# Casting layer 1's weights to bf16 during layer 0's attention instead of in layer 1's first chunk

## The chip, the cores and the metric

The kernel runs as one program on all 8 cores of one Trainium2 chip. Each core computes one of the 8 sequences of the batch, with nothing exchanged between cores. The metric is the device time in microseconds of the slowest core.

## The reference, cut to what matters

A sequence has 2048 tokens of 1024 features. Two layers follow each other:

```
# layer 0
xn = layernorm(x)
s = latent_attention(xn)            # 16 heads, causal, 64 content + 32 rope dims
g = silu(moe(xn))                   # 8 experts, top 2, and a shared one; hidden size 2048
x1 = x + s * g
# layer 1
xn = layernorm(x1)
h = relu(xn @ W1 + b1)              # 1024 -> 4096
g = silu(h @ W2 + b2)               # 4096 -> 1024
xt = layernorm(xn)
K = mix(xt, mk) @ Wk.T; V = mix(xt, mv) @ Wv.T; R = sigmoid(mix(xt, mr) @ Wr.T)
S = scan(S * decay + K)             # over the tokens
s = xn + (R * ((S * first + K) * V)) @ Wo.T
out = x1 + s * g
```

`mix` blends each token with the one ahead of it. All weights of layer 1 come as f32; the kernel multiplies in bf16.

## The kernel before

Five instruction queues are written by hand: SY (SyncE), TE (TensorE), V (VectorE), S (ScalarE) and G (GpSimd, POOL in the profile). Each queue runs in order, and a `wait` blocks everything behind it on that queue. A DMA that changes the type is issued on G. Every operation goes through one helper, so all rows of the profile carry line 133; operations are told apart by the names of their tiles.

Layer 0 (`build_l0`) runs in this order: layer norm and gating, the nine experts, projections, attention, and the update `x1 = x + s*g` in four groups of 512 tokens.

Attention goes over eight pairs of heads, `hp` 0 to 7. A head's inner loop goes over 16 key tiles of 128 tokens: TE computes scores, S takes the exponential into one of three `expT` buffers, G multiplies the diagonal block by a mask, TE multiplies by `vT`. Between these pieces, the list `nxt` of tasks prepares the next pair: its first task issues weight loads on G (`kdw`, `vdw`, `qdw`; ahead of them `krw`, `krwp`, `qrw`, `qrwp` at every second pair), the following ones are TE's projections with these weights. At the start of a head, `emit_norm` normalises the head before it, in four groups of 512 tokens: S makes a row (`row_a`), TE broadcasts it, S makes `wsb`, V multiplies into one of two `ao_sb` buffers (it first waits until the store that last read this buffer has landed), and G stores it to `aout` in DRAM.

The update's results for the last two groups, `x1t`, are stored to DRAM by G; the first two (`x1c`) also stay in SBUF, where layer 1 takes them. The tokens of the last stores are returned as the entry barrier of layer 1.

Layer 1 (`build_l1`) goes over four chunks of 512 tokens. Each uses the same 96 weight tiles of 128x8x128 (256 KB in bf16): 32 of W1, 8 each of Wk, Wv, Wr and Wo, 32 of W2. `wtile` brings them, in this order, into six `pool` buffers. In chunk 0 a tile is loaded on G from f32 with a cast, and SY then stores it as bf16 to `wl1` in DRAM; the buffer is free once TE has used it and the store has landed. In chunks 1 to 3 SY loads the bf16 tile from `wl1`. The layer norm of chunk ci+1 (`ln_head`, `mix_head`) stands between Wo and W2 of chunk ci, and that of chunk 0 directly behind the update. x1 of chunks 2 and 3 is reloaded from DRAM by G (`x1c<-x`).

In `build_l1` the barrier is waited for by V ahead of the first mix and by S ahead of the first W1 eviction.

Of the kernel before, what the change touches and what calls it, by code (L numbers as in the profile page):

```python
# [348 lines left out]
    return tk  # L349


def build_l0(P, t, aps, x_in_ap, x1_out_ap, sems, dram):
    V, S, TE, G, SY = (P.on("vector"), P.on("scalar"), P.on("tensor"),
                       P.on("gpsimd"), P.on("sync"))
    toks = P.toks
# [16 lines left out]
    for qg in range(NQG):  # L372
# [10 lines left out]
        for kc in range(8):  # L383
# [6 lines left out]
            tk = V.tensor_mul(scr[:], scr[:], t.bc_b[:, 0:QG]).then_inc(sems["v"], 1)  # L390
# [13 lines left out]
        tk = V.tensor_copy(t.logits[:, sl], t.pb[4][0:8, 0:QG]).then_inc(sems["v"], 1)  # L404
# [15 lines left out]
        tk = V.tensor_copy(t.lb_tok[:, 0:32], t.pb[5][:, 0:32]).then_inc(sems["v"], 1)  # L420
# [4 lines left out]
        tk = V.memset(t.junk[:], 0.0).then_inc(sems["v"], 1)  # L425
# [4 lines left out]
        tk = V.memset(t.junk[:], 0.0).then_inc(sems["v"], 1)  # L430
# [4 lines left out]
        tk = V.memset(t.junk[:], 0.0).then_inc(sems["v"], 1)  # L435
# [3 lines left out]
        tk = V.memset(t.junk[:], 0.0).then_inc(sems["v"], 1)  # L439
# [4 lines left out]
        tk = V.memset(t.junk[:], 0.0).then_inc(sems["v"], 1)  # L444
# [4 lines left out]
        for i in range(4):  # L449
# [5 lines left out]
            tk = V.tensor_copy(t.mask_fm[:, qg * QG + i * 128:qg * QG + (i + 1) * 128],  # L455
                               t.pb[5][0:8, 0:128]).then_inc(sems["v"], 1)
# [13 lines left out]
    for e in range(9):  # L470
        tk_wd = None
        if e < 8:
            for qg in range(NQG):
# [8 lines left out]
                tk = V.tensor_copy(t.cbc[qg][:], t.pb[6][:, 0:QG]).then_inc(sems["v"], 1)  # L482
# [98 lines left out]
    for qg in range(NQG):  # L581
        sl = slice(qg * QG, (qg + 1) * QG)
        for oc in range(2):
            b = oc
# [4 lines left out]
            tk = mh.then_inc(sems["t"], 1)  # L589
# [6 lines left out]
        for oc in range(4):  # L596
            b = 2 + oc % 2
# [335 lines left out]
        task()  # L933
    for task in pair_tasks(0):
        task()
    for hp in range(8):
        nxt = []
        if hp < 7:
            if hp % 2 == 1:
                nxt += rope_tasks(hp // 2 + 1)  # L940
            nxt += pair_tasks(hp + 1)
        for hl in range(2):
            tk_av = flash_head(hp * 2 + hl, nxt)
        for task in nxt:
            task()
        toks[("pairfree", hp % 2)] = tk_av
        toks[("pairwfree", hp % 2)] = tk_av
        toks[("packfree", hp % 3)] = tk_av
        if hp == 7:
            for E_ in (SY, G):  # L950
                E_.wait(pair_toks[("prod", 7)])
                E_.wait(pair_toks.get(("prods", 7)))
                E_.wait(pair_toks[("vT", 7)])
                E_.wait(pair_toks.get(("vTs", 7)))
                E_.wait(quad_toks[("ropec", 3, False)])
                E_.wait(quad_toks[("ropec", 3, True)])
                E_.wait(toks[("vTfree", 0)])
            tk_wo = P.dma(G, "wo", t.wo_sb[:], aps["wo"])
            tk_xt0 = P.dma(SY, "xt0", t.xtile[0][:], x_in_ap[:, :, 0:QG])
            SY.waits(moe_acc_toks)  # L960
            tk_cb0 = P.dma(SY, "cb0", t.ctile[0][:], dram["comb"][:, :, 0:QG])
# [13 lines left out]
    for tt in range(NQG):  # L975
# [13 lines left out]
        for oc in range(8):  # L989
            b = oc % 2  # L990
# [28 lines left out]
    return [toks[("x1out", 0)], toks[("x1out", 1)]]  # L1019


def build_l1(P, t, aps, x1_in_ap, out_ap, sems, entry_bar=None, wl1=None):
    V, S, TE, G, SY = (P.on("vector"), P.on("scalar"), P.on("tensor"),
                       P.on("gpsimd"), P.on("sync"))
    toks = P.toks
# [3 lines left out]
    def x1load(ci):  # L1029
        if ci >= NTC:  # L1030
            return
        b = ci % 2
        if ci < 2:
            if entry_bar is not None:
                x1tok[ci] = toks[("x1add", ci)]
            else:
                SY.wait(toks.get(("x1free", b)))
                x1tok[ci] = P.dma(SY, f"x1c{b}", t.x1cb[b][:],
                                  x1_in_ap[:, :, ci * TC:(ci + 1) * TC])
        else:  # L1040
            G.wait(toks.get(("x1free", b)))
            x1tok[ci] = P.dma(G, f"x1g{b}", t.x1cb[b][:],
                              x1_in_ap[:, :, ci * TC:(ci + 1) * TC])
    x1load(0)
    x1load(1)
    pool_i = [0]

    def wtile(src_ap):
        i = pool_i[0]
        b = i % NPOOL  # L1050
        pool_i[0] += 1
        ser = i % 96
        chunk = i // 96
        G.wait(toks.get(("poolfree", b)))
        G.wait(toks.get(("poolwb", b)))
        SY.wait(toks.get(("poolfree", b)))
        SY.wait(toks.get(("poolwb", b)))
        if wl1 is None:
            tk = P.dma(G, f"wt{b}", t.pool[b][:], src_ap)
        elif chunk == 0:  # L1060
            tk = P.dma(G, f"wt{b}", t.pool[b][:], src_ap)
            SY.wait(tk)
            tkw = P.dma(SY, f"wls{b}", wl1[ser], t.pool[b][:])
            toks[("wl1w", ser)] = tkw
            toks[("poolwb", b)] = tkw
        else:
            SY.wait(toks[("wl1w", ser)])
            tk = P.dma(SY, f"wth{b}", t.pool[b][:], wl1[ser])
        return b, tk
# [60 lines left out]
    def mix_head(ci):  # L1130
        tk_xnb, tk_bc3 = heads[ci]
        dif = t.dif2[ci % 2]
        V.wait(tk_bc3); V.wait(tk_xnb); V.wait(tk_vecs)
        V.wait(toks.get(("xt1free",)))
        for kc in range(8):
            V.tensor_mul(t.xt1[:, kc, :], t.xnc[:, kc, :], t.bc_c[:, 0:TC])
        tk = V.memset(t.junk[:], 0.0).then_inc(sems["v"], 1)
        V.wait(tk)
        for kc in range(8):
            V.tensor_scalar(t.xt1[:, kc, :], t.xt1[:, kc, :],  # L1140
                            t.l1vecs[:, LNW, kc:kc + 1], t.l1vecs[:, LNB, kc:kc + 1],
                            ALU.mult, ALU.add)
        tk_xt1 = V.memset(t.junk[:], 0.0).then_inc(sems["v"], 1)
        V.wait(tk_xt1); V.wait(cxtok[0])
        for kc in range(8):
            V.tensor_sub(dif[:, kc, 1:TC], t.xt1[:, kc, 1:TC], t.xt1[:, kc, 0:TC - 1])
            V.tensor_sub(dif[:, kc, 0:1], t.xt1[:, kc, 0:1], t.carry_x[:, kc:kc + 1])
        tk_dif = V.memset(t.junk[:], 0.0).then_inc(sems["v"], 1)
        V.wait(tk_dif)
        V.wait(toks.get(("mixfree", "mix0")))  # L1150
        if ci == 0 and entry_bar is not None:
            V.waits(entry_bar)
        for kc in range(8):
            V.scalar_tensor_tensor(t.mix0[:, kc, 1:TC], dif[:, kc, 1:TC],
                                   t.l1vecs[:, MIXK, kc:kc + 1],
                                   t.xt1[:, kc, 0:TC - 1], ALU.mult, ALU.add)
            V.scalar_tensor_tensor(t.mix0[:, kc, 0:1], dif[:, kc, 0:1],
                                   t.l1vecs[:, MIXK, kc:kc + 1],
                                   t.carry_x[:, kc:kc + 1], ALU.mult, ALU.add)
        tk_mixk = V.memset(t.junk[:], 0.0).then_inc(sems["v"], 1)  # L1160
        mheads[ci] = (tk_xt1, tk_dif, tk_mixk)
# [3 lines left out]
    for ci in range(NTC):  # L1165
# [1 line left out]
        xc = t.x1cb[bi]  # L1167
        sl = slice(ci * TC, (ci + 1) * TC)
        tk_xnb, tk_bc3 = heads[ci]
        if ci == 0 and entry_bar is not None:  # L1170
            S.waits(entry_bar)
        TE.wait(tk_xnb)
        for oc in range(32):
            wb, tk_w = wtile(aps["w1"][oc])
# [372 lines left out]
def build_program_fused(packed, const):  # L1547
    nc = bass.Bass("TRN2", target_bir_lowering=False)
    x_in = nc.dram_tensor("x", [128, 8, T], F32, kind="ExternalInput").ap()
    out = nc.dram_tensor("out", [128, 8, T], F32, kind="ExternalOutput").ap()  # L1550
    need = list(dict.fromkeys(L0_INPUTS + L1_INPUTS))
    aps = declare_inputs(nc, packed, const, need)
    dram = {
        "xspill": nc.dram_tensor("xspill", [128, 8, T], F32, kind="Internal").ap(),
        "comb": nc.dram_tensor("comb", [128, 8, T], F32, kind="Internal").ap(),
        "aout": nc.dram_tensor("aout", [128, 8, T], BF16, kind="Internal").ap(),
        "x1": nc.dram_tensor("x1", [128, 8, T], F32, kind="Internal").ap(),
        "wl1": nc.dram_tensor("wl1", [96, 128, 8, 128], BF16, kind="Internal").ap(),
    }
    lay = Bump()  # L1560
    t = NS()
    alloc_shared(nc, lay, t)
    base0 = lay.mark()
    alloc_l0(nc, lay, t)
    l0_peak = lay.pos
    rL1 = Bump()
    rL1.pos = base0
    alloc_l1(nc, rL1, t)
    lay.pos = max(l0_peak, rL1.pos)
    t.pb = [nc.alloc_psum_tensor(f"pb{i}", [128, QG], F32) for i in range(8)]  # L1570
    t.pav = {qg: t.pb[4 + qg] for qg in range(NQG)}
    P = Prog(nc)
    sems = mk_sems(P)
    x1_toks = build_l0(P, t, aps, x_in, dram["x1"], sems, dram)
    out_toks = build_l1(P, t, aps, dram["x1"], out, sems, entry_bar=x1_toks,
                        wl1=dram["wl1"])
    P.on("sync").waits(out_toks)
    with nc.Block() as block:
        P.finalize(block)
    return nc  # L1580
# [24 lines left out]
```

## Time and profile before

| what | value |
|---|---|
| median of 5 runs | 5993.09 us (5991.4 to 6492.11) |
| the profiled execution | 5994.4 us |
| its span on the slowest core (core 2) | 5992.7 us |
| spans of the 8 cores | 5957.3 to 5992.7 us |
| PE, DVE, ACT, POOL busy | 84%, 32%, 19%, 11% |
| mean granted TensorE clock | 0.856 |
| bytes moved by DMA | 383.01 MB |

Busy shares are means over the whole span. The slices of the page split it into 40 pieces of 150 us: a digit is the busy tenth of the engine in that slice, PEclk the clock that was granted to TensorE. Expert work ends near 3376 us, attention near 4826 us, the update at 4931 us; layer 1 takes the rest.

### The profile page before, as it was taken

Reading aid. Unit: us, or ns where it says so; the run is one execution under the profiler, and the core shown is the slowest. Engines: PE = TensorE matmul, PEld = TensorE weight load, DVE = VectorE, ACT = ScalarE, POOL = GpSimd, SP = SyncE. Lnnn points to the kernel's source line nnn. Section 1 sums busy time; section 2 is a strip of 40 time slices with the busy share of each in tenths; the row PEclk is TensorE's granted clock in tenths of the full one; section 3 lists DMA queues with packets and bytes.
Section 4 is the critical chain, followed back from the end, with each engine's and each line's share of the span. In section 5 each row is a group of like instructions: output and inputs, shape, how many; then the busy total and the mean of one; then the engine's idle time right before and its main releaser. Section 6 shows DMA issues by size and latency. Waiting matters only on the chain.

```text
span 5992.7 us, 65309 instructions; the slowest of 8 cores (5957.3 to 5992.7 us)
## 1 busy us (share of the span) xinstructions
PE 5026.1 (84%) x19928; PEld 2001.3 (33%) x19928; DVE 1913.1 (32%) x3119; ACT 1111.3 (19%) x1862; POOL 677.2 (11%) x1122
## 2 busy tenths in 40 slices
PE   3699999999999999999999757777777756777786
PEld 0144444444444444444444311112121122233233
DVE  2442333324232332423212261313131033543433
ACT  1110101101010110101011013333434421121210
POOL 1101011010201101020111101111111101100000
PEclk8799999999999999999999875657565578888898
DMA  2222335262534526253352400000000168744343
GB/s 57 43 39 67 64 49 79 38 93 39 70 58 52 79 38 89 39 76 54 52 76 41 62 2 9 8 9 4 6 11 6 32 186 174 157 142 121 90 141 102
DMA packets 182999, 383.01 MB, mean 64 GB/s; under 512 B 20105, under 2 KB 28426, under 8 KB 181266
## 3 DMA queue, kind: packets, MB, share of 16 engines
q0 software_dynamic: 109536, 248.04, 26.9%
q1 hardware_dynamic: 73138, 130.79, 7.5%
q8 instruction: 185, 3.03, 0.2%
q14 instruction: 140, 1.15, 0.1%
HBM read 404.44 MB, written 121.63 MB: 88 GB/s over the span
## 4 chain that ended last, share of the span: by engine, by line
PE 75%; DMA 8%; DVE 6%; issue 6%; ACT 4%; SPq 1%; POOL 0%; ACTq 0%; DVEq 0%; POOLq 0%
PE pb L133 75%; DMA wu_sb<-wu 3%; ACT expT L133 1%; DMA wl<-pool 1%; DMA pool<-w 1%; DVE mix L133 1%; DMA pool<-wl 1%; DVE xn_f L133 1%; DVE dif L133 1%; DMA atile<-aout 1%; ACT wsb L133 1%; SPq L133 1%; DVE Ss L133 1%; ACT row_a L133 1%; DVE qpk L133 0%
## 5 line engine op out<-in xcount | busy, mean ns | idle before, releaser
L133 PE MATMUL pb<-xn,wg_sb 128*128 128x512 bf16 x4608 | 1105.7, 383 | 41.2 <-DMA wu_sb<-wu 41.2
L133 PE MATMUL pb<-xn,wu_sb 128*128 128x512 bf16 x4608 | 1092.6, 380 | 0.0
L133 PE MATMUL pb<-hprime,wd_sb 128*128 128x512 bf16 x4608 | 996.0, 379 | 0.0
L133 ACT ACTIVATE sg<-pb 128x512 f32<-128x512 f32 x576 | 343.9, 597 | 2654.8 <-PE pb L133 2654.8
L133 DVE TENSOR_TENSOR sg<-sg,pb 128x512 f32<-128x512 f32 x512 | 352.1, 688 | 1062.3 <-PE pb L133 1062.3
L133 PEld LDWEIGHTS pb<-xn,wg_sb 128*128 128x128 bf16 x4608 | 452.9, 99 | 607.7 <-issue 75.5
L133 PEld LDWEIGHTS pb<-xn,wu_sb 128*128 128x128 bf16 x4608 | 452.4, 98 | 549.6 <-issue 10.5
L133 PEld LDWEIGHTS pb<-hprime,wd_sb 128*128 128x128 bf16 x4608 | 450.9, 98 | 543.7
L133 ACT ACTIVATE expT<-pb,neg 128x512 bf16<-128x512 f32 (+3 forms) x640 | 399.2, 624 | 600.6 <-PE pb L133 578.5
L133 DVE COPY eo<-pb 128x512 f32<-128x512 f32 x288 | 199.1, 691 | 789.7 <-PE pb L133 789.7
L133 PE MATMUL pb<-qpk,kpk 128*128 128x512 bf16 (+3 forms) x640 | 309.2, 483 | 128.5 <-ACT expT L133 45.6
L133 PE MATMUL pb<-expT,vT 128*65 128x512 bf16 (+3 forms) x640 | 316.3, 494 | 96.6 <-PE pb L133 2.6
L133 DVE TENSOR_TENSOR hprime<-sg,cbc 128x512 bf16<-128x512 f32 x512 | 354.4, 692 | 53.4
L133 POOL DMA_DIRECT2D comb<-eo x288 | 237.5, 825 | 1011.9 <-DVE eo L133 962.6
L133 PE MATMUL pb<-xnb_c,pool 128*128 128x512 bf16 x1024 | 241.1, 397 | 63.7 <-ACT gt L133 23.8
L133 POOL DMA_DIRECT2D wg_sb<-wg x144 | 81.7, 567 | 1717.8 <-PE pb L133 1704.1
L133 PE MATMUL pb<-h,pool 128*128 128x512 bf16 x1024 | 232.7, 389 | 16.0 <-DMA pool<-w 11.3
L133 PE MATMUL pb<-mix,pool 128*128 128x512 bf16 x768 | 189.3, 411 | 64.8 <-DVE junk L133 59.9
L133 POOL TENSOR_TENSOR expT<-expT,mask 128x128 bf16<-128x128 bf16 x256 | 114.4, 447 | 1037.0 <-ACT expT L133 1025.0
L133 PE MATMUL pb<-row_a,ones_row 1*64 1x512 f32 (+1 forms) x144 | 137.2, 1053 | 103.7 <-ACT row_a L133 96.8
L133 PEld LDWEIGHTS pb<-qpk,kpk 128*128 128x128 bf16 x640 | 65.7, 103 | 398.4 <-issue 398.4
L133 PEld LDWEIGHTS pb<-expT,vT 128*65 128x65 bf16 x640 | 79.9, 125 | 324.2 <-issue 324.2
(158 smaller groups left out, 2780.2 us busy)
## 6 DMA issues: line engine op xcount, KB each, us to landing
comb<-eo POOLq DMA_DIRECT2D x288, 256.0 KB, 4.1
pool<-wl SPq DMA_DIRECT2D x288, 256.0 KB, 2.7
wg_sb<-wg POOLq DMA_DIRECT2D x144, 256.0 KB, 3.9
wu_sb<-wu POOLq DMA_DIRECT2D x144, 256.0 KB, 4.8
wd_sb<-wd POOLq DMA_DIRECT2D x9, 4096.0 KB, 36.0
wl<-pool SPq DMA_DIRECT2D x96, 256.0 KB, 6.6
pool<-w POOLq DMA_DIRECT2D x64, 256.0 KB, 7.4
x<-x SPq DMA_DIRECT2D x4, 2048.0 KB, 31.7
```

What stands on the lines that cost most here:

```text
L133: inst = getattr(eng, name)(*a, **k)
```

## The change

Three things change.

- At the end of each of the first six head pairs, 16 DMAs are put into G's queue. Each copies one weight tile of layer 1 from its f32 input to `wl1` in DRAM, with the cast to bf16. They go round six semaphores, and each waits until the copy six before it has landed.
- In layer 1 the tiles of chunk 0 are loaded like those of the others: by SY, from `wl1`. The loads with a cast on G and the stores to `wl1` are gone.
- The entry barrier of layer 1 is waited for by all five queues ahead of everything in layer 1 except the reuse of the x1 tokens, in place of the two later waits.

```
+    wcv_last = [None] * 6
     for hp in range(8):
...
         toks[("packfree", hp % 3)] = tk_av
+        if wl1_pre is not None and hp < 6:
+            srcs, wl1_ap = wl1_pre
+            for j in range(16):
+                ser = hp * 16 + j
+                st = ser % 6
+                G.wait(wcv_last[st])
+                wcv_last[st] = P.dma(G, f"wc{st}", wl1_ap[ser], srcs[ser])
+                toks[("wl1w", ser)] = wcv_last[st]
...
+    if entry_bar is not None:
+        for E_ in (V, S, TE, G, SY):
+            E_.waits(entry_bar)
     x1load(0)
     x1load(1)
...
         if wl1 is None:
             tk = P.dma(G, f"wt{b}", t.pool[b][:], src_ap)
+        elif pre_wl1:
+            SY.wait(toks[("wl1w", ser)])
+            tk = P.dma(SY, f"wth{b}", t.pool[b][:], wl1[ser])
         elif chunk == 0:
...
-        if ci == 0 and entry_bar is not None:
-            V.waits(entry_bar)
...
-        if ci == 0 and entry_bar is not None:
-            S.waits(entry_bar)
...
+    wsrcs = ([aps["w1"][oc] for oc in range(32)]
+             + [aps["wk"][oc] for oc in range(8)]
+             + [aps["wv"][oc] for oc in range(8)]
+             + [aps["wr"][oc] for oc in range(8)]
+             + [aps["wo1"][oc] for oc in range(8)]
+             + [aps["w2"][ic] for ic in range(32)])
+    x1_toks = build_l0(P, t, aps, x_in, dram["x1"], sems, dram,
+                       wl1_pre=(wsrcs, dram["wl1"]))
     out_toks = build_l1(P, t, aps, dram["x1"], out, sems, entry_bar=x1_toks,
-                        wl1=dram["wl1"])
+                        wl1=dram["wl1"], pre_wl1=True)
```

## Rows read from the trace of the kernel before

**Rows 1.** The page, busy tenths in 40 slices and the granted clock.
```profile
PE   3699999999999999999999757777777756777786
PEclk8799999999999999999999875657565578888898
```

**Rows 2.** Windows from the first W1 to the last K matmul, chunks 0 and 3.
```profile
core 2: us, PE busy (x) PEld busy (x) DVE busy (x) ACT busy (x) POOL busy (x), PEclk, DMA share, GB/s
4970.20:5066.70 96.50, 80.51 (x320) 32.20 (x320) 25.28 (x59) 21.99 (x32) 20.43 (x38) 0.90 0.94 188
...
5761.10:5833.70 72.60, 71.58 (x320) 31.49 (x320) 11.03 (x16) 24.06 (x35) 0.86 (x1) 0.97 0.58 169
```

**Rows 3.** Waits of PE in 4970 to 5067 us: total, times, longest.
```profile
PE pb L133 <- DMA pool<-w: 10.8, 5, 3.5
PE pb L133 <- DMA pool<-wk: 3.7, 3, 2.3
```

**Rows 4.** Windows from Wo's end to W2's end, chunks 0 and 1.
```profile
5144.80:5246.30 101.50, 75.05 (x278) 27.63 (x278) 37.68 (x81) 11.46 (x17) 14.48 (x27) 0.85 0.77 163
5411.00:5497.00 86.00, 71.36 (x278) 28.34 (x278) 37.68 (x81) 11.46 (x17) 0.00 (x0) 0.84 0.36 99
```

**Rows 5.** Windows at the boundary from pair 3 to pair 4, and behind it.
```profile
4189.00:4208.30 19.30, 10.36 (x13) 1.70 (x14) 3.42 (x5) 7.08 (x12) 4.20 (x8) 0.50 0.12 20
4208.30:4236.00 27.70, 21.01 (x60) 6.23 (x60) 11.51 (x21) 11.93 (x20) 2.13 (x5) 0.81 0.04 5
```

**Rows 6.** Timeline of the same boundary: start, duration, operation, idle before and releaser.
```profile
4188.57 0.43 POOL L133 TENSOR_TENSOR expT<-expT,mask 128x128 bf16<-128x128 bf16 x1 [0.92 <-ACT expT L133]
...
4200.00 0.68 DVE L133 TENSOR_TENSOR ao_sb<-pav_sb,wsb 64x512 bf16<-64x512 f32 x1 [3.02 <-ACT wsb L133]
...
4205.84 0.57 POOL L133 DMA_DIRECT2D kdw<-kdec  x1
...
4208.32 1.01 PE L133 MATMUL pb<-kvn,kdw 128*128 128x512 bf16 x2 [2.47 <-DMA kdw<-kdec]
```

**Rows 7.** DMA queues in 4970 to 5040 us: packets, MB, share of 16 engines.
```profile
q0 software_dynamic: 3662, 6.68, 66.6%
q1 hardware_dynamic: 3247, 5.93, 23.8%
```

**Rows 8.** Timeline from the update's end to the first W1 matmul.
```profile
4928.18 1.28 ACT L133 ACT_TABLE_LOAD   x1
...
4931.28 0.62 ACT L133 CAST xb_bf<-x1c 128x512 bf16<-128x512 f32 x1
...
4931.37 0.85 POOL L133 DMA_DIRECT2D x<-x1t  x1 [15.02 <-DVE carry_x L133]
...
4970.19 2.29 PE L133 MATMUL pb<-xnb_c,pool 128*128 128x512 bf16 x5 [10.95 <-DVE junk L133]
```

**Rows 9.** DMA issues: KB, us to landing; third x1 store, a small SP load.
```profile
x<-x1t POOLq DMA_DIRECT2D x1, 2048.0 KB, 7.5
...
mask<-mask SPq DMA_DIRECT2D x1, 32.0 KB, 2.8
```

**Rows 10.** The page's DMA issues, median us to landing.
```profile
wg_sb<-wg POOLq DMA_DIRECT2D x144, 256.0 KB, 3.9
...
x1c<-x POOLq DMA_DIRECT2D x2, 2048.0 KB, 26.1
```

**Rows 11.** Timeline and issues of the load burst at attention's entry, first and last of nine.
```profile
3376.41 0.56 POOL L133 DMA_DIRECT2D wkv<-wkv  x1 [3.88 <-DMA comb<-eo]
...
3380.62 0.60 POOL L133 DMA_DIRECT2D qdw<-qdec  x1
...
qdw<-qdec POOLq DMA_DIRECT2D x1, 128.0 KB, 17.6
```

More of the change, by code:

```diff
@@ L349, in bcast2, with build_l0 @@
     return tk
-def build_l0(P, t, aps, x_in_ap, x1_out_ap, sems, dram):
+def build_l0(P, t, aps, x_in_ap, x1_out_ap, sems, dram, wl1_pre=None):
     V, S, TE, G, SY = (P.on("vector"), P.on("scalar"), P.on("tensor"),
@@ L1019, in build_l0, with build_l1 @@
     return [toks[("x1out", 0)], toks[("x1out", 1)]]
-def build_l1(P, t, aps, x1_in_ap, out_ap, sems, entry_bar=None, wl1=None):
+def build_l1(P, t, aps, x1_in_ap, out_ap, sems, entry_bar=None, wl1=None,
+             pre_wl1=False):
     V, S, TE, G, SY = (P.on("vector"), P.on("scalar"), P.on("tensor"),
@@ L1573, in build_program_fused @@
     sems = mk_sems(P)
-    x1_toks = build_l0(P, t, aps, x_in, dram["x1"], sems, dram)
+    wsrcs = ([aps["w1"][oc] for oc in range(32)]
[6 more added lines that the diff above has]
+                       wl1_pre=(wsrcs, dram["wl1"]))
     out_toks = build_l1(P, t, aps, dram["x1"], out, sems, entry_bar=x1_toks,
-                        wl1=dram["wl1"])
+                        wl1=dram["wl1"], pre_wl1=True)
     P.on("sync").waits(out_toks)
```

## The prediction

> **What bounds the kernel now.** I read the page first, then the stages. The 40 slices show PE near full in the expert stage (slices 2 to 21), and after it about seven tenths with a lower clock: attention up to 4806 us, the residual update up to 4930 us, and layer 1 to the end [rows 1]. The change touches attention, the seam between update and layer 1, and the first of layer 1's four token chunks.
>
> The stretches of layer 1 come next. From its first W1 matmul to the last K matmul, each chunk runs the same 320 matmuls; the first takes 96.5 us, the last 72.6 us [rows 2]. Of the wait list in that first stretch, 10.8 and 3.7 us are waits for weight tiles [rows 3]; DMA engines are 0.94 busy there, against 0.58 in the last chunk [rows 2]. The second and third chunks hold a stall of another kind, beside the 2 MB reload of x1 that takes 26.1 us to land [rows 10] and that the first chunk doesn't have; so the last chunk is the clean yardstick. From the end of Wo to the end of W2, the first chunk takes 101.5 us, the second 86.0 us [rows 4]. The first chunk is thus starved by DMA: it casts every tile from f32 and writes it back as bf16.
>
> Then one pair boundary in attention. Its 19.3 us hold 10.36 us of PE work, at a granted clock of 0.50, the 1.2 GHz level [rows 5]. POOL does its last mask multiply at 4188.57 us; then the normalisation goes through ACT, PE, DVE and POOL; PE ends up waiting 2.47 us for kdw, which POOL could issue only at 4205.84 us [rows 6]. POOL is no bound by busy time, but its queue stands in PE's path here.
>
> **Removed: the casts and write-backs of chunk 0.** In a 70 us piece of W1, the POOL queue held 66.6% of the 16 DMA engines and carried 6.68 MB [rows 7], so 0.666 x 69.8 = 46.5 us for 25.5 tiles of 262,144 bytes: 1.82 us of all engines for a cast tile. The SP queue carried 5.93 MB in 23.8%, which is 16.6 us for 22.6 tiles: 0.73 us for a plain one. Afterwards chunk 0 loads plain tiles, as the last chunk does. It gains 96.5 - 72.6 = 23.9 us in W1 and K and 101.5 - 86.0 = 15.5 us in the W2 stretch. Between the two (V, R, the scan, Wo) PE waits for DVE, not weights; I take nothing there. Sum: -39.4 us.
>
> **Moved: the wait for the x1 stores.** Before, only DVE (ahead of the first mix) and ACT (ahead of the first W1 eviction) waited for them, and the layer norm covered the store. Now all five queues wait before anything of layer 1, the small SP loads included. The last store is issued at 4931.37 us [rows 8]; the one before it, with no cast loads behind it, landed in 7.5 us [rows 9], so about 4938.9. Only then does SP issue l1vecs and b1; a 32 KB load on SP took 2.8 us when little else was queued [rows 9]: 4941.7. ACT stands behind l1vecs with two table loads and two small activations, 3.1 us from 4928.18 to the first cast at 4931.28 [rows 8], now until 4944.8. The first layer norm starts 4944.8 - 4931.3 = 13.5 us late, and everything in it up to the first W1 matmul (4970.19) follows. The six first weight tiles now come behind the wait on SP too; at 0.73 us each they land within the 39 us of layer norm. If that cover were gone they would cost about 4.4 us plus a landing, once. SP's 96 waits for finished copies cost nothing at 0.32 us of issue. Sum: +13.5 us.
>
> **Added: 96 DRAM to DRAM casting copies on POOL's queue, 16 at each of six pair boundaries.** Six may be open; copy 7 waits for copy 1, and so on. They stand after the last mask multiply of pair hp. Queued behind them on POOL are the four aout stores of the pending head, the next head's masks, and the kdw/vdw/qdw loads (with krw, krwp, qrw, qrwp at every second boundary). DVE waits for the store of ao_sb 0 before its third normalisation multiply; ACT waits for that multiply before its fourth wsb; ACT's exps stand behind that; PE then has two score banks full and stops.
>
> Issue alone is 16 x 0.57 us, about 9 us, and fits in the 11.0 us from the end of the mask (4189.0) to the third multiply (4200.00) [rows 6]. The transfers don't fit. With T us of engine time per copy and 2.1 us of latency (a first cast tile lands in 3.9 us [rows 10], less 1.82), copy 16 lands at 4189.0 + 2.1 + 16T. The aout store, queued behind six open copies, lands 0.5 us later, and the third multiply starts then. From there the fourth multiply, two store issues, a mask and kdw follow, 3.8 us to kdw's issue instead of 5.84, since ACT and PE have done their part of the fourth row meanwhile; kdw then lands as before. Delay per boundary: 2.1 + 16T + 0.5 - 11.0 - 2.0 = 16T - 10.4 us.
>
> No row shows a copy with DRAM at both ends. Nearest is the burst of POOL loads at attention's entry: nine loads of 2,560 KB in cast form, first issue at 3376.41, last landing 17.6 us after an issue at 3380.62, thus 21.8 us [rows 11]; less 2.1, over ten tiles: 1.97 us, or 1.82 if the 512 KB that SP loads meanwhile are taken off. Below, T can't be under the plain 0.73 (delay 1.3 us, six make 8). Above I bound it by a cast load and a plain store together, as chunk 0 does them: 2.55 (30.4 us, six make 182). I take 2.0, the value of a full POOL queue: 21.6 us, six make +130 us. PE's clock is already at its low level in that stretch and rises to 0.81 in the next 27.7 us [rows 5]; I add nothing for a later rise.
>
> The Trainium skill (HBM Reference, Specifications (TRN2)) gives about 358 GB/s per core when both cores of a pair stream. By it a copy that reads 512 KB and writes 256 KB takes an estimated 2.2 us, and the sum below would be 19 us higher; no run here shows that limit with DRAM at both ends.
>
> **Sum.** +130 + 13.5 - 39.4 = +104 us. Against the profiled execution, 5994.4 us, that is 6098; that execution stands 1.3 us above the median of the runs, so 6097.
>
> **Rivals.**
> (a) The copies hide. If T is near 0.73 us, or the copies aren't what releases the aout store, the cover of 11 us holds: 8 + 13.5 - 39.4 = -18 us, 5975 us. For it: DMA engines are 0.04 to 0.12 busy around the boundary [rows 5]. Against it: every cast row gives 1.8 us or more. It decides where 6(16T - 10.4) = 26, at T = 0.92 us. The Trainium skill (DMA: Bandwidth & Descriptors, Rules for kernel authors) advises issuing a DMA early, computing, and waiting late, which is this rival; the trace has room on the DMA engines, but POOL waits for the copies in its own queue.
> (b) The copies are dearer than a load and a store: T = 3.0 us, delay 37.6, six make 226, sum +200, 6193 us. For it: both ends are in DRAM and all cores copy at about the same time. Against it: the write is only half the bytes of the read.
> (c) Chunk 0 gains nothing, for instance because its tiles wait for something other than the cast: +130 + 13.5 = +144, 6137 us. Against it: chunks 1 to 3 run on just such loads.
> (d) Copies at about T = 0.9 cancel the gain: no change.
>
> **How the numbers follow.** The forecast (T from 1.3 to 2.55, sums from +37 to +156) has 0.62; (a) 0.13, (b) 0.15, (c) 0.06, (d) 0.04. The forecast's own range is 6030 to 6149. The range goes to 6020 below and 6180 above, into part of (b), leaving out (a), (d) and the dear half of (b). About 0.2% (12 us) is what a measurement here can tell from no change. Faster: 0.13. Same: 0.04. Slower: 0.83.
>
> **What would show it.** In the changed profile, at each of the first six pair boundaries: the copies in POOL's row within a few us of the last mask, the fourth aout store about 21 us late against PE's last scores, and PE idle for about that long waiting on ACT or kdw; boundary seven unchanged. The DMA slices of attention rise from near zero. Copies should land 2 us apart when six are open. In layer 1, first cast of the layer norm 13.5 us later after the last x1 add, chunk 0's W1 and K in about 73 us and its DMA share near 0.6, with no wl store. Wrong would be the prediction if the copies land under 1 us apart, if the aout store lands ahead of the open copies (then the delay is six copies shorter), or if attention grows by much more than six equal steps.

## The result, and the profile after

The changed kernel takes 6111.73 us (median of 6 runs); the kernel before took 6002.26 us (median of 10). Executions in which a group of cores ran at a lower clock than the rest, and such cores in a profile, are left out from here on: without them the ratio is 1.0179, with a 95% interval of 1.0154 to 1.0203. That is 1.8% slower, about 107 us on a kernel of 5992 us. The forecast was 6097 us, +104.

The profiled execution has spans of 6062.2 to 6096.3 us; the rows below are of core 0, the slowest.

The page of the changed kernel, busy tenths and granted clock:

```profile
PE   3699999999999999999999566557666757787786
PEclk8799999999999999999999766556565557798898
```

Against [rows 1], the attention slices are emptier and there are more of them. A boundary between two head pairs shows why. Timeline of the changed kernel, the boundary from pair 3 to pair 4 (the one of [rows 6]); the last column is the idle time before the instruction and what ended it:

```profile
4259.40 0.42 POOL L133 TENSOR_TENSOR expT<-expT,mask 128x128 bf16<-128x128 bf16 x1 [0.92 <-ACT expT L133]
4259.90 2.95 POOL L133 DMA_DIRECT2D wl<-wr  x6
...
4266.09 0.49 POOL L133 DMA_DIRECT2D wl<-wr  x1 [3.23 <-DMA wl<-wr]
...
4268.58 0.49 POOL L133 DMA_DIRECT2D wl<-wr  x1 [2.01 <-DMA wl<-wr]
...
4288.33 0.49 POOL L133 DMA_DIRECT2D wl<-wo  x1 [2.12 <-DMA wl<-wo]
4288.84 1.05 POOL L133 DMA_DIRECT2D aout<-ao_sb  x2
4296.06 0.68 DVE L133 TENSOR_TENSOR ao_sb<-pav_sb,wsb 64x512 bf16<-64x512 f32 x1 [28.24 <-DMA aout<-ao_sb]
4296.89 0.59 ACT L133 ACTIVATE wsb<-pb 64x512 f32<-64x512 f32 x1 [25.58 <-DVE ao_sb L133]
...
4298.51 0.58 PE L133 MATMUL pb<-qpk,kpk 128*128 128x512 bf16 x1 [23.55 <-ACT expT L133]
...
4299.85 0.58 POOL L133 DMA_DIRECT2D kdw<-kdec  x1
```

The idle column shows the whole chain. Six copies go out at once, the other ten each wait for an earlier one and are issued 2.5 us apart; the aout stores stand behind them on POOL. DVE waits 28.24 us for an aout store, ACT 25.58 us for DVE, PE 23.55 us for ACT's exponential. From the last mask to the next weight load it is now 40.45 us, where [rows 6] have 17.27. The six boundaries of this core measure 42.41, 41.05, 40.63, 40.45, 39.62 and 36.94 us against 17.63 to 17.27 on the kernel before: 137 us in all. The attention of this core is 140 us longer than the median of before, so little is left for anything but the boundaries.

Windows of the changed kernel: chunk 0 from the first W1 to the last K matmul, from Wo's end to W2's end, and the boundary above (columns as in [rows 2]):

```profile
5120.80:5192.30 71.50, 71.18 (x313) 31.69 (x318) 24.90 (x59) 21.98 (x32) 0.00 (x0) 0.96 0.52 141
5271.20:5356.30 85.10, 70.27 (x272) 28.17 (x276) 37.00 (x80) 11.19 (x17) 0.00 (x0) 0.84 0.34 98
4259.80:4302.00 42.20, 9.78 (x12) 1.68 (x13) 3.42 (x5) 7.11 (x12) 11.97 (x25) 0.50 0.81 108
```

Chunk 0 lost its weight waits: 71.5 us where [rows 2] have 96.5, and about 86 us (85.1 in a window cut by 0.8) where [rows 4] have 101.5. At the boundary PE is busy 9.78 us of 42.2, where [rows 5] have 10.36 of 19.3.

The seam between update and layer 1, timeline of the changed kernel, to be read beside [rows 8]:

```profile
5067.56 0.85 POOL L133 DMA_DIRECT2D x<-x1t  x1 [12.97 <-DVE x1t L133]
5076.17 0.33 SPq L133 DMA_DIRECT2D l1vecs<-l1vecs  x1
...
5078.38 1.28 ACT L133 ACT_TABLE_LOAD   x1 [14.03 <-DMA b<-b]
...
5081.47 0.62 ACT L133 CAST xb_bf<-x1c 128x512 bf16<-128x512 f32 x1
...
5120.79 1.49 PE L133 MATMUL pb<-xnb_c,pool 128*128 128x512 bf16 x3 [11.33 <-DVE junk L133]
```

The first cast comes 13.9 us after the store is issued; before, it came 0.1 us ahead of it.

Times of the stages, the median over the cores of each profile, worked out from the first occurrences of five instructions on each core. Attention is the wkv load to the wo load; seam is the last x1t store to the first W1 matmul; chunk 0 is that matmul to the chunk's output store; "rest" ends with the span. The row "spread" is of cores 4 to 7, "16 open" of all but 2 and 3; "in the expert phase" is the second profile of that kernel.

| kernel | up to attention | attention | update | seam | chunk 0 | rest |
|---|---|---|---|---|---|---|
| before | 3370.8 | 1429.8 | 127.8 | 38.8 | 288.4 | 725.5 |
| changed | 3374.1 | 1556.1 | 129.7 | 52.3 | 249.9 | 724.2 |
| copies only | 3374.1 | 1565.8 | 123.9 | 38.8 | 286.0 | 730.1 |
| half the copies | 3368.9 | 1449.0 | 128.1 | 38.8 | 284.8 | 721.9 |
| 16 open | 3362.9 | 1546.5 | 126.1 | 38.8 | 281.7 | 723.9 |
| into SBUF | 3367.4 | 1511.6 | 126.0 | 37.3 | 282.8 | 724.3 |
| barrier only | 3372.6 | 1430.4 | 128.9 | 55.0 | 283.5 | 721.5 |
| spread | 3369.6 | 1435.1 | 127.2 | 53.1 | 249.7 | 732.7 |
| spread, old barrier | 3374.1 | 1439.0 | 126.1 | 43.9 | 250.2 | 734.5 |
| spread, early loads | 3369.2 | 1441.0 | 124.5 | 38.8 | 251.2 | 724.8 |
| in the expert phase | 3369.5 | 1428.7 | 129.4 | 38.8 | 251.6 | 728.5 |

Changed against before: attention +126.3, seam +13.5, chunk 0 -38.5, sum +101.3 us. The three columns that the prediction left alone add 3.9 us, which makes 105.2.

### The profile page after: what moved, and what is told of

Read it like the earlier page. It is cut to its first block, busy times and chain, and to the rows that moved or that the text cites. A ratio compares the mean times of both kernels' runs of the same rounds, so it can differ in the third digit from the quotient of the medians.

```text
span 6096.3 us, 64820 instructions; the slowest of 8 cores (6062.2 to 6096.3 us)
## 1 busy us (share of the span) xinstructions
PE 4980.8 (82%) x19535; PEld 2003.3 (33%) x19928; DVE 1914.1 (31%) x3119; ACT 1110.6 (18%) x1862; POOL 669.9 (11%) x1122
## 4 chain that ended last, share of the span: by engine, by line
PE 75%; DMA 9%; DVE 6%; issue 6%; ACT 3%; SPq 1%; POOL 1%; DVEq 0%; ACTq 0%; POOLq 0%; another core or an unknown queue 0%
PE pb L133 75%; DMA wu_sb<-wu 3%; DMA wl<-w 2%; ACT expT L133 1%; DMA aout<-ao_sb 1%; DVE mix L133 1%; DMA atile<-aout 1%; DVE dif L133 1%; DMA pool<-wl 1%; SPq L133 1%; DVE xn_f L133 1%; DVE Ss L133 1%; DVE qpk L133 0%; ACT wsb L133 0%; DVE xnc L133 0%
## 5 line engine op out<-in xcount | busy, mean ns | idle before, releaser
L133 PE MATMUL pb<-qpk,kpk 128*128 128x512 bf16 (+3 forms) x612 | 294.6, 481 | 268.7 <-ACT expT L133 180.3
```

The lines of the kernel that those rows point to most:

```text
L133: inst = getattr(eng, name)(*a, **k)
```

## The experiments

The theory is the prediction's: the loss is the transfer time of 16 queued copies, less a cover of 11 us, passed on by the aout store; the barrier costs the landing of the last store; chunk 0 gains what its casts cost. The rivals are given with each run.

**One part alone: the copies.** The kernel before, with the 96 copies at their places, into a tensor that nothing reads; chunk 0 stays as it was.

```
         toks[("packfree", hp % 3)] = tk_av
+        for j in range(16):
+            ser = hp * 16 + j              # for hp < 6
+            st = ser % 6
+            G.wait(wcv_last[st])
+            wcv_last[st] = P.dma(G, f"wc{st}", dram["wlc"][ser], srcs[ser])
```

> This is the kernel before with only the 96 copies added at the six pair boundaries; they write a DRAM tensor that nothing reads, and chunk 0 of layer 1 casts and writes back as before. Theory (POOL's queue is held by the copies, and the aout store lands behind them): the six boundaries cost what they cost in the changed kernel, 137 us in its profile (103 to 137 by core), so +125 us +-25 against the kernel before. Rival (the loss in the changed kernel comes from elsewhere, for instance the seam, and the copies are mostly hidden): below +40 us.

Its runs take 6142.90, 6132.56 and 6114.19 us, beside a single run of the kernel before on the same chip, 5990.08 us: +124 to +153 us, where 100 to 150 was expected. Attention takes 1565.8 us, +136. On the slowest core, last mask to next load is 41.64, 45.35, 44.38, 44.18, 44.23 and 40.38 us. The loss of the changed kernel is wholly there; the rival falls.

**One part alone: the barrier.** The kernel before with the five waits ahead of layer 1 and without the two late ones.

```
+    if entry_bar is not None:
+        for E_ in (V, S, TE, G, SY):
+            E_.waits(entry_bar)
     x1load(0)
```

> This is the kernel before with only the entry barrier of layer 1 moved ahead of everything. The prediction's step gives +13.5 us: first cast of the layer norm at the landing of the last x1 store plus the l1vecs load plus the table loads. Rival (the wait is mostly covered): within 5 us of before. In the profile: first cast of chunk 0's layer norm 13 to 14 us after the last x1 store is issued.

Its runs take 6009.22, 6014.36 and 6017.30 us beside the same 5990.08 us: +19 to +27, from one run of before and without an interval. The seam grows by 16.2 us (the median of the cores), and chunk 0 is 4.9 us shorter; all columns together give +11 us, so the size of the whole stays uncertain. Timeline of its slowest core:

```profile
4952.47 0.85 POOL L133 DMA_DIRECT2D x<-x1t  x1 [27.19 <-DVE x1t L133]
4962.15 0.33 SPq L133 DMA_DIRECT2D l1vecs<-l1vecs  x1
...
4967.60 0.62 ACT L133 CAST xb_bf<-x1c 128x512 bf16<-128x512 f32 x1
```

First cast 15.1 us after the store's issue, somewhat above the 13 to 14 expected, because the store took 9.6 us to land here. The step is confirmed in place and, with 16.2 us against 13.5, roughly in size; that the wait is covered is refuted.

**The waits or the transfers?** Copies only, but going round 16 semaphores, so that POOL never waits for a copy of its own boundary.

```
-                st = ser % 6
+                st = ser % 16
```

> The kernel before with the 96 unread copies at the six boundaries, but going round 16 semaphores instead of 6, so that no copy waits for another of its boundary and POOL is free after 16 issues, about 8 us. Theory (the transfers ahead of the aout store in the DMA queue are what counts): the first aout store is issued on time and still lands after the copies, the gap from the last mask to the next weight load stays at 40 to 45 us as with six open. Rival (the waits in POOL's own queue are what costs): the gap falls to 17 to 25 us.

The ratio is 1.0224 (1.0014 to 1.0435), too wide to say more than slower; the boundaries decide. Timeline of its slowest core at the same boundary:

```profile
4251.75 0.43 POOL L133 TENSOR_TENSOR expT<-expT,mask 128x128 bf16<-128x128 bf16 x1 [0.92 <-ACT expT L133]
4252.25 3.91 POOL L133 DMA_DIRECT2D wlc<-wr  x8
...
4256.14 3.83 POOL L133 DMA_DIRECT2D wlc<-wo  x8
...
4259.96 0.55 POOL L133 DMA_DIRECT2D aout<-ao_sb  x1
4260.73 0.52 POOL L133 DMA_DIRECT2D aout<-ao_sb  x1 [0.22 <-issue]
4288.14 0.68 DVE L133 TENSOR_TENSOR ao_sb<-pav_sb,wsb 64x512 bf16<-64x512 f32 x1 [27.98 <-DMA aout<-ao_sb]
```

POOL issued the first aout store at 4259.96 us, 8.2 us after the mask, and DVE still waited 27.98 us for it. The gaps on this core are 38.68 to 41.13 us, on core 4 38.96 to 39.59; the slowest core of the changed kernel, with six open, has 36.94 to 42.41. So the waits in POOL's queue are not what costs; the transfers ahead of the store are.

**Half the copies.** Copies only, with `for j in range(8)`, thus 48 in all.

> The kernel before with 8 copies instead of 16 at each of the six boundaries (48 in all, read by nothing). Theory (delay per boundary = 16T - 10.4 with T near 2.2 us, that is copies times T less a cover of about 11 us): the delay is 8 x 2.2 - 10.4 = 7 us per boundary instead of 23 to 27, about +45 us in all. Rival (a fixed cost of starting such copies, or delay in proportion to the copies without a cover): half of the full count's, 12 to 13 us per boundary, +75 us.

The one run takes 6042.61 us, beside 5989.10 and 6005.93 us of before (+45 was expected). On its slowest core the gaps are 24.21, 25.16, 21.47, 25.80, 25.27 and 19.18 us. Less 17.3 each, that is 1.9 to 8.5 us, mean 6.2, where 7 was forecast and 12 to 13 by the rival. On the slowest cores half the copies cost a fourth (6.2 us against 26.0 a boundary), in the attention medians a seventh (+19.2 us against +136): there is a cover, and the proportional rival falls. Its size is less sure: a line through both counts on the slowest cores has (26.0 - 6.2) / 8 = 2.5 us a copy and a cover of 13.6 us, where the formula takes 2.0 and 10.4. The two are different executions in which a copy need not cost the same, so this is an estimate.

**Another destination.** Copies only, cast into six scratch tiles of SBUF that are free in attention, in place of DRAM; POOL also waits for the last of them behind the last head pair.

```
-                wcv_last[st] = P.dma(G, f"wc{st}", wl1_ap[ser], srcs[ser])
+                wcv_last[st] = P.dma(G, f"wc{st}", t.wcx[st][:], srcs[ser])
```

> The kernel before with the 96 copies at the boundaries, six open, but written to SBUF scratch in bf16 instead of DRAM. The read is the same 512 KB, the 256 KB write to DRAM is gone. Theory (memory bandwidth that cores share sets T): T falls from about 2.2 to 1.5 to 1.8 us, the gap from last mask to the next load to 32 to 37 us. Rival (the DMA engines' work on a casting row sets T, wherever it goes): the gap stays at 40 to 45 us.

The ratio is 1.0114 (1.0051 to 1.0178). Gaps are 29.41 to 33.13 us on the slowest core, a little under the 32 to 37 expected. Timeline of that core at the same boundary, of the ten waiting copies the middle ones:

```profile
4238.52 0.42 POOL L133 TENSOR_TENSOR expT<-expT,mask 128x128 bf16<-128x128 bf16 x1 [0.92 <-ACT expT L133]
...
4249.59 0.53 POOL L133 DMA_DIRECT2D wcx<-wo  x1 [0.70 <-DMA wcx<-wr]
4250.85 0.53 POOL L133 DMA_DIRECT2D wcx<-wo  x1 [0.73 <-DMA wcx<-wr]
4252.09 0.53 POOL L133 DMA_DIRECT2D wcx<-wo  x1 [0.71 <-DMA wcx<-wr]
...
4264.44 0.68 DVE L133 TENSOR_TENSOR ao_sb<-pav_sb,wsb 64x512 bf16<-64x512 f32 x1 [17.51 <-DMA aout<-ao_sb]
```

A copy lands each 1.25 us here; in the changed kernel's rows above, the seventh copy is issued at 4266.09 and the sixteenth at 4288.33 us, 2.5 us each. Over the whole boundary the difference is smaller: from the mask's end to the third multiply it takes 25.5 us here and 36.2 there. The destination matters at these boundaries, and the rival, that a casting row costs the same wherever it goes, falls. That a DRAM destination is slow in itself isn't shown, though. At the last boundary of core 4 the changed kernel's copies, with DRAM at both ends, also follow each other at 1.25 us:

```profile
4621.19 0.49 POOL L133 DMA_DIRECT2D wl<-w  x1 [0.77 <-DMA wl<-w]
4622.48 0.49 POOL L133 DMA_DIRECT2D wl<-w  x1 [0.81 <-DMA wl<-w]
4623.71 0.49 POOL L133 DMA_DIRECT2D wl<-w  x1 [0.75 <-DMA wl<-w]
```

What sets the two speeds is taken up in the last section.

**The copies spread out.** The changed kernel, with one copy behind the scores of eight key tiles in each of the first 12 heads.

```
             sc_q[kt] = emit_scores(kt)
+            if kt in (1, 3, 4, 5, 6, 7, 8, 9):
+                one_copy()
```

> The changed kernel, but the same 96 copies stand one at a time in POOL's queue, 8 in each of the first 12 heads, behind the mask multiplies of key tiles 1 and 3 to 9, each still waiting for the copy six before. Theory (the loss is the queueing of 16 at once, and the chunk 0 gain is real): the boundaries return to 17.3 us between last mask and the next load, attention costs at most 15 us more than before (0.5 us of POOL issue per copy, partly ahead of a mask), and the sum is -39 + 13.5 + 0..15 = -26 to -11 us against before. Rival (the copies cost POOL or memory time wherever they stand): attention still 60 us or more longer, the kernel slower than before.

Runs: 5989.19, 5990.83 and 5981.30 us, beside the one run of before, 5990.08 us: level with it or up to 9 us faster. The boundary gaps are 17.27 to 17.64 us again, attention is 5.3 us longer than before (at most 15 expected), chunk 0 at 249.7 us. The rival, copies costly anywhere, falls. But the kernel missed the -11 to -26 us expected. Its columns give -14 us, with a last column 7.2 us longer than before, for which no run shows a cause.

**Spread, and the barrier back.** As above, with the two late waits restored and SyncE waiting for the last x1 add.

```
+    SY.wait(toks[("x1last",)])
     x1load(0)
```

> As the spread copies, and the entry barrier back at its two old places (VectorE ahead of the first mix, ScalarE ahead of the first W1 eviction); SyncE waits only for the last x1 add before it loads layer 1's tiles. Theory: 13.5 us less than with spread copies alone, so -40 to -25 us against before. Rival: the barrier's place is covered, same time as with spread copies alone.

Runs: 5978.57, 5968.76 and 5973.82 us, 16 us below the one run of before, where 25 to 40 was expected. The seam fell to 43.9 us, not to 38.8: SyncE's new wait stood ahead of l1vecs, on which ScalarE depends. The wait moved behind them:

```
     tk_c2 = P.dma(SY, "l1const", dst[:], aps[nm])     # l1vecs, b1
+    SY.wait(toks[("x1last",)])
```

> Copies spread over the first 12 heads, old barrier places, and SyncE waits for the last x1 add behind the l1vecs and b1 loads instead of ahead of them. Theory: the stretch from the last x1 store to the first W1 matmul returns from 44 to 39 us; attention stays 6 to 10 us longer than before (POOL issue beside the masks); chunk 0 at 250 us instead of 288. Sum about -28 us against before. Rival: the 5 us in that stretch are not the small loads, and it stays at 44 us.

The seam is back at 38.8 us, so the small loads were the cause. Runs: 5958.97 and 5965.61 us, beside 5970.08 to 5997.80 us of before. The same kernel again:

> The kernel with the copies spread over attention and the early small loads, timed again: 25 to 33 us faster than before, some 8 us slower than with the copies in the expert phase, since its attention measured 1433 to 1445 us against 1429 to 1433. Rival: no difference between the two places.

The ratio is 0.9968 (0.9929 to 1.0006), thus 19 us faster, less than the 25 to 33 expected, and the interval holds no change. Attention is 1441.0 us, 11 above before. A copy's issue takes 0.5 us of POOL close to a mask, which may be why; no run shows it.

**The copies in the expert phase.** The same, with one copy behind the wg and wu loads of 12 of an expert's 16 tiles, experts 1 to 8.

```
             tk_wd = P.dma(G, "wd", t.wd_sb[:], aps["wd"][e])
+            if mc >= 4:
+                one_copy()
```

> The 96 copies stand in the expert phase instead, one behind the wg and wu loads of 12 of the 16 tiles of each of the first eight experts; old barrier places; the small loads of layer 1 early. Theory: PE bounds the expert phase and a tile lasts 13.8 us, so a copy of 2 us behind two loads is covered; attention returns to 1430 us, chunk 0 is 250 us: about -36 us against before. Rival (the copies delay wg or wu, or the wd load and the accumulating stores): the stretch up to attention, 3371 us before, grows by 10 us or more.

In its first profile cores 4 to 7 took 5933.6 to 5958.0 us, and one run took 5954.27 us. The same kernel again:

> The kernel with the copies in the expert phase, timed again for an interval against before. From the undisturbed cores of its first profile (5934 to 5958 us against 5957 to 5993 of before): 35 to 45 us faster than before, 5950 to 5958 us. Rival (the first profile's undisturbed cores were favoured by the others' delay): within 12 us of before.

The ratio is 0.9939 (0.9917 to 0.9961): 0.6% or 37 us faster than before, and the rival falls. Its interval overlaps that of the copies in attention, so the two times don't settle which place is better; the attention columns, 1428.7 against 1441.0 us, speak for this one. Timeline of POOL in its expert phase:

```profile
411.19 0.55 POOL L133 DMA_DIRECT2D wg_sb<-wg  x1 [12.24 <-PE pb L133]
411.74 0.54 POOL L133 DMA_DIRECT2D wu_sb<-wu  x1
412.26 0.51 POOL L133 DMA_DIRECT2D wl<-w  x1
```

POOL idles 12.24 us of each 13.8 there. Nothing grows: the stretch up to attention is 3369.5 us against 3370.8, attention 1428.7 against 1429.8.

## Why the prediction was right, point by point

**Chunk 0, -39.4 us.** Measured -38.5 (288.4 to 249.9), made of 25.0 and about 15.5 us in the two stretches on the slowest cores, and nothing between them, as taken. The yardstick, the last chunk's 72.6 us, gave 71.5 us on the slowest core.

**The seam, +13.5 us.** Measured +13.5. The parts were off on the slowest core and cancelled: the store landed in 8.5 us instead of 7.5, the small loads in 1.8 instead of 2.8.

**The boundaries, +130 us.** Measured +126.3 as a median, 137 on the slowest core. The chain was as forecast, instruction by instruction. T was taken as 2.0; on the slowest core the third multiply starts 36.2 us after the mask's end (4296.06 - 4259.82), so T = (36.2 - 2.1 - 0.5) / 16 = 2.1 us. The estimate of 2.2 us, worked out from the 358 GB/s per core that the Trainium skill gives with both cores of a pair streaming (HBM Reference, Specifications (TRN2)), lies as near. That 2.0 came so close is partly luck. It was read from casts into SBUF, and casts into SBUF took (25.5 - 2.6) / 16 = 1.4 us by the same formula when these copies were sent there. Nor is T one value: the six steps were taken as equal, but over all cores the gaps run from 27.77 us (core 4, last) to 45.26 us (core 5, first), a T of 1.3 to 2.4 us. Their mean is what hit. The copies that wait were forecast 2 us apart and are 2.5 us apart on the slowest core. The last term, "less 2.0", holds: 3.79 us from multiply to kdw's issue where 3.8 was forecast.

**Cover of 11 us.** That there is one is shown by half the copies, a fourth of the cost or less; 13.6 us is the estimate from both counts.

**What counted as a doubt.** The prediction allowed that the store might overtake the open copies; with 16 open DVE waited 28 us for it, so it doesn't. Rival (a), that the copies hide, is wrong at this place and right at another: in the expert phase they do. Rival (b), 3.0 us per copy, (c), no gain in chunk 0, and (d), a gain cancelled by cheap copies, are excluded by the rows above.

**What the range held.** Spread of the cores: 113 to 140 us in attention (1542.4 to 1569.5 against 1429.8), and the slowest core sets the time. The prediction had no term for that.

## What to carry to other kernels

Moving a load off a stage that starves for DMA is worth the difference to the same stage where it doesn't starve (here 25.0 us, where the waits listed in [rows 3] are 14.5 us). But the new place must be judged by the queue it enters: what stands behind it on the issuing engine and behind its data in the DMA queue. Here some 200 us of transfers (96 x 2.1) cost 126 us at six boundaries where a 64 KB store behind them releases three engines, and nothing in a phase where POOL idles 12 us of each 14. A group of transfers behind one another hid only up to the slack of the next small DMA. One at a time, the same bytes cost 5 to 11 us between the masks of attention and nothing in the expert phase.

## What the runs showed of the hardware that was not expected

A copy from DRAM to DRAM went in fewer packets than one into SBUF. DMA queues of a boundary with 16 open, and of the same with SBUF as destination (packets, MB, share of 16 engines):

```profile
q0 software_dynamic: 576, 4.33, 85.1%
```

```profile
q0 software_dynamic: 2368, 4.33, 93.6%
```

Both carry 16 tiles and two aout stores or a little more; four times as many packets take less time (windows of 26 us against 38). The number of packets doesn't set the time here.

The same 16 copies ran at very different speeds. DMA issues and queue of the changed kernel, core 4 at its last boundary (26 us), then core 5 at its first (32 us):

```profile
q0 software_dynamic: 576, 4.33, 81.8%
...
wl<-w POOLq DMA_DIRECT2D x16, 256.0 KB, 6.9
```

```profile
q0 software_dynamic: 402, 3.43, 96.2%
...
wl<-w POOLq DMA_DIRECT2D x16, 256.0 KB, 13.9
```

By share and bytes, a tile of 262,144 bytes took 0.818 x 26 / 16.5 = 1.3 us of all engines in the one and 0.962 x 32 / 13.1 = 2.35 us in the other. In the second the engines were busy nearly all the while, yet moved less. Cores 4 and 5 copied at about the same time at the first boundary (3692.8 and 3693.2 us) and apart at the last (4614.4 and 4634.8); with the gain from the SBUF destination this points to memory bandwidth that cores share. A comparison over all boundaries says the same. Take the cores to have started together, and each group of 16 copies to last from its first issue to its last landing. Core 5 then copied during nearly all of core 4's first group, which lasted 40 us, and during a tenth of its last, which lasted 23 us. Over the 48 groups of the changed kernel the length goes with the share in which the neighbour (0 and 1, 2 and 3, and so on) also copies, with a correlation of 0.84, and hardly with the same share of the other two cores of the die, 0.22. The clocks of two cores' traces have no common zero, so this is argued, not shown; no run lets one core of a pair copy alone.
